# Experts' second products over four PSUM banks instead of three, with the turned routing scores sharing the bank of the turned rows

**Trace summary.** How to read it: one execution, slowest core, us unless ns; L and a number is a source line. 1 busy time by engine, 2 the same in 40 slices (tenths; PEclk the granted TensorE clock), 3 DMA queues, 4 the chain that set the end, 5 groups by cost and what they waited for, 6 DMA issues and landing times. The chain is left out here.

```text
span 5147.4 us, 91556 instructions
## 1 busy us (share of the span) xinstructions
PE 4691.5 (91%) x30810; PEld 4419.7 (86%) x30810; DVE 3364.0 (65%) x9549; ACT 2283.2 (44%) x6372; POOL 562.3 (11%) x530
## 2 busy tenths in 40 slices
PE   4775799899899989989989998998999699999999
PEld 4775599899889889989988998998999599999999
DVE  4555566666666766666666666676667477777776
ACT  2443555455555545545555555554554122222222
POOL 1122100000000000000000000000000133333333
PEclk8887799999999999999999999999999799999999
DMA  6452000000000000000000000000000100000000
GB/s 140 97 124 61 13 1 1 1 20 1 1 20 1 1 2 20 1 1 20 1 1 16 6 1 1 20 1 1 11 1 1 38 19 18 18 18 18 18 18 18
DMA packets 65157, 99.50 MB, mean 19 GB/s; under 512 B 3763, under 2 KB 60674, under 8 KB 61120
## 3 DMA queue, kind: packets, MB, share of 16 engines
q1 hardware_dynamic: 61312, 90.31, 7.0%
q0 software_dynamic: 944, 2.42, 0.3%
q10 hardware_dynamic: 2560, 2.36, 0.2%
HBM read 65.88 MB, written 29.20 MB: 18 GB/s over the span
## 5 line engine op out<-in xcount | busy, mean ns | idle before, releaser
L643 ACT ACTIVATE att_prob<-att_s,att_npeak 99x198 f32<-99x198 f32 x1536 | 640.1, 422 | 1221.4 <-DVE att_npeak L816 1175.5
L816 DVE TENSOR_REDUCE att_npeak<-att_s 99x2 f32<-99x396 f32 x768 | 436.0, 568 | 892.3 <-PE att_s L988 890.2
L971 PE MATMUL att_o<-att_probT,att_vx 99*96 99x198 f32 (+1 forms) x3072 | 683.2, 345 | 1.3 <-ACT att_probT L633 1.3
L988 PE MATMUL att_s<-att_kx,att_qx 96*99 96x198 f32 (+1 forms) x3072 | 657.4, 336 | 3.3 <-DVE att_xres L782 2.5
L1356 PE MATMUL ffn_y<-ffn_down,ffn_hidden 128*128 128x192 f32 x3564 | 634.8, 328 | 6.7 <-DVE ffn_acc L1268 4.8
L1356 PEld LDWEIGHTS ffn_y<-ffn_down,ffn_hidden 128*128 128x128 f32 x3564 | 585.6, 190 | 28.4 <-DVE ffn_acc L1268 27.4
L971 PEld LDWEIGHTS att_o<-att_probT,att_vx 99*96 99x96 f32 (+1 forms) x3072 | 509.5, 182 | 42.4 <-issue 32.7
L988 PEld LDWEIGHTS att_s<-att_kx,att_qx 96*99 96x99 f32 (+1 forms) x3072 | 517.1, 168 | 18.4 <-issue 4.4
L806 DVE TENSOR_SCALAR att_prob<-att_prob,att_total 99x198 f32<-99x198 f32 x1536 | 458.9, 342 | 26.9
L1134 POOL TENSOR_TENSOR ffn_hidden<-ffn_relu 128x384 f32<-128x384 f32 x462 | 379.4, 827 | 708.6 <-ACT ffn_relu L1163 400.2
L1163 ACT ACTIVATE ffn_relu<-ffn_h 128x384 f32<-128x384 f32 x231 | 113.3, 490 | 706.2 <-PE ffn_h L1345 705.9
(11 more groups left out here) (201 smaller groups left out, 9368.6 us busy)
## 6 DMA issues: line engine op xcount, KB each, us to landing
tok_pixels<-in_x SPq DMA_DIRECT2D x24, 1568.0 KB
ffn_hid<-hidden SPq DMA_DIRECT2D x34, 288.0 KB, 2.9
att_xres<-hidden SPq DMA_DIRECT2D x8, 1188.0 KB
hidden<-att_xres SPq DMA_DIRECT2D x8, 1188.0 KB
out_hidden<-ffn_acc SPq DMA_DIRECT2D x33, 288.0 KB, 2.3
hidden<-tok_rows SPq DMA_DIRECT2D x8, 1176.0 KB
att_oT<-in_L_attn_qkv_w ACTq DMA_DIRECT2D x1, 1536.0 KB, 11.4
tok_posb<-in_L_tok_pos_embedding POOLq DMA_DIRECT2D x1, 1176.0 KB, 42.6
```

What stands on the lines that cost most here:

```text
L643: ins = nc.scalar.activation(prob[:, i % 2, h, :], s_bank[i % 2][0:HALF, h * NTOK:(h + 1) * NTOK], ACT.Exp, bias=npeak[:, i % 2, h:h + 1], ...
L816: nc.vector.tensor_reduce(npeak[:, i % 2, :], s_bank[i % 2][0:HALF, 0:2 * NTOK].rearrange("p (h k) -> p h k", h=2), AX.X, ALU.max, negate= ...
L971: ins = nc.tensor.matmul(o_bank[j % 2][0:M, 0:NTOK], vx[:, p % 2, 2 * b + k, v0:v0 + M], probT[:, j % 2, k * NTOK:(k + 1) * NTOK], start=( ...
L988: ins = nc.tensor.matmul(s_bank[i % 2][0:HALF, h * NTOK:(h + 1) * NTOK], qx[0:K, p % 2, head, q0:q0 + HALF], kx[0:K, p % 2, head, b * NTOK ...
```

**Starting point.**

- median of 3 runs: 5148.42 us (5146.3 to 5152.68)
- profiled execution: 5149.14 us, span 5147.4 us
- PE busy: 4691.5 us (91%)
- PEld busy: 4419.7 us (86%)
- DVE busy: 3364.0 us (65%)
- ACT busy: 2283.2 us (44%)
- POOL busy: 562.3 us (11%)

**Reference program.**

```python
def _mlp(x, wfc, wproj):
    h = jnp.square(jax.nn.relu(x @ wfc))
    return h @ wproj
...
shared = _mlp(x, w_fc_sh, w_proj_sh)
logits = xf.astype(jnp.float32) @ router_w.T
scores = jax.nn.sigmoid(logits)
_, idx = jax.lax.top_k(scores + balance_bias, K)          # K = 2 of E = 8
tw = jnp.take_along_axis(scores, idx, axis=-1)
tw = tw / (tw.sum(-1, keepdims=True) + 1e-20)
combine = (jax.nn.one_hot(idx, E, dtype=tw.dtype) * tw[..., None]).sum(1)
h = jnp.square(jax.nn.relu(jnp.einsum('nc,ech->neh', xf, w1)))
y = jnp.einsum('neh,ehc->nec', h, w2)
routed = jnp.einsum('nec,ne->nc', y, combine)
return shared + routed.reshape(Bx, Tx, Cx)
```

**Change tried.** The nine times three y products of a block go round four banks, product number k*TB + t to bank (k*TB + t) % 4, where each tile t had its own. The wait before a product is for the sum of the product four before it, where it was for the one three before it; the first four of a block (first three, before) wait for all sums of the block before. The fourth bank is that of the turned routing scores, which are now turned into the first of the two banks of the turned rows. The numbers of matmuls, loads, waits and sums are the same.

```diff
--- before.py
+++ after.py
@@ -1020,6 +1020,7 @@
     MLPS = EXPERTS + 1
     HID = MLPS * DIM
     HT = (HID + 127) // 128
+    YB = 4
     with ExitStack() as ctx:
         m = Memory(nc, ctx, "ffn")
         hid = m.sb("hid", [128, 2, TB, DIM])
@@ -1046,8 +1047,7 @@
         top = m.sb("top", [128, TB, 1])
         t_bank = [m.bank(f"t{i}") for i in range(2)]
         h_bank = [m.bank(f"h{i}") for i in range(2)]
-        y_bank = [m.bank(f"y{i}") for i in range(3)]
-        r_bank = m.bank("r")
+        y_bank = [m.bank(f"y{i}") for i in range(YB)]
         w_in, router_in, w_made, ranks_made, hid_in = m.sem("w_in"), m.sem("router_in"), m.sem("w_made"), m.sem("ranks_made"), [m.sem(f"hid_in{i}") for i in range(2)]
         norm_made, turned, high_made, xT_made, dve_step = (m.sem("norm_made"), m.sem("turned"), m.sem("high_made"),
                                                            m.sem("xT_made"), m.sem("dve_step"))
@@ -1221,7 +1221,7 @@
 
                     if 0 in parts:
                         dve.wait_ge(routed, it + 1)
-                        step(nc.vector.tensor_scalar(expo[:, :, :], view(r_bank[:, :], [[128, TB], [1, EXPERTS]]), 1.0, None, ALU.add))
+                        step(nc.vector.tensor_scalar(expo[:, :, :], view(t_bank[0][:, :], [[128, TB], [1, EXPERTS]]), 1.0, None, ALU.add))
                         step(nc.vector.reciprocal(sc[:, :, :], expo[:, :, :]))
                         step(nc.vector.tensor_tensor(sb_[:, :, :], sc[:, :, :], const(bb[:, :]), ALU.add))
                     for part, cur, pick in ((1, sb_, first), (2, left, second)):
@@ -1259,7 +1259,7 @@
                     for t in range(TB):
                         n = it * TB * MLPS + k * TB + t
                         dve.wait_ge(down_done, n + 1)
-                        y = y_bank[t][:, 0:DIM]
+                        y = y_bank[(k * TB + t) % YB][:, 0:DIM]
                         if k == 0:
                             nc.vector.tensor_tensor(acc[:, s, t, :], y, hid[:, s, t, :], ALU.add).then_inc(summed, 1)
                         else:
@@ -1327,7 +1327,7 @@
                     pe.wait_ge(expo_made, k + 1)
                     for t in range(TB):
                         cols = slice(t * 128, (t + 1) * 128)
-                        ins = nc.tensor.transpose(r_bank[:, cols], odds[:, cols], ident[:, :])
+                        ins = nc.tensor.transpose(t_bank[0][:, cols], odds[:, cols], ident[:, :])
                     ins.then_inc(routed, 1)
 
                 def ups(k, numbers):
@@ -1351,9 +1351,9 @@
                     for t in range(TB):
                         n = it * TB * MLPS + k * TB + t
 
-                        pe.wait_ge(summed, (n - TB + 1 if k else it * TB * MLPS) + PRIMED)
+                        pe.wait_ge(summed, (n - YB + 1 if k * TB + t >= YB else it * TB * MLPS) + PRIMED)
                         for i, j in enumerate(parts):
-                            ins = nc.tensor.matmul(y_bank[t][:, 0:DIM], hidden[:, j, t * 128:(t + 1) * 128],
+                            ins = nc.tensor.matmul(y_bank[(k * TB + t) % YB][:, 0:DIM], hidden[:, j, t * 128:(t + 1) * 128],
                                                    down[:, e, i, :], start=(i == 0), stop=(i == len(parts) - 1))
                         ins.then_inc(down_done, 1)
 
```

**Predicted.** PE was taken to bound the experts' stage: 26.2 us of waits removed, less 3.7 us given back and 3 us remaining, leaves about 19 us. Forecast 5129.5 us, range 5124 to 5143 us.

**Effect.** New time over old: 0.9964, so close to no change.

The changed kernel takes 5125.26 us (median of 7 runs, 5123.22 to 5134.48) against 5146.3 us for the kernel before (median of 7 runs beside them). The ratio is 0.9964, with a 95% interval of 0.9954 to 0.9973: 0.36% less, about 18.5 us; the two medians lie 21.0 us apart. The profiled execution took 5123.73 us, and the granted clock of PE is 1.00 of full speed (2.4 GHz) from 4130 to 5100 us in both traces.

A forecast was written before the change was run, and what follows sets the result against it.

The forecast's parts named there:

- PE bounds the stage: Experts' stage: PE's weight loads run back to back except for 16.4 us before the first products and 26.2 us of waits.
- 26.2 us removed: Experts' stage: all 62 waits for DVE's sums, two in a block, go with four banks, 26.2 us.
- 3.7 us given back: Experts' stage: a group after a wait takes 1.92 us instead of 1.98, so 62 x 0.06 = 3.7 us return.
- About 0.1 us stays in each of 31 blocks: Second group that waited: PE arrives 0.34 us earlier, DVE does not; the second product still waits, 3 us in all.
- The shared bank costs nothing: Bank of turned rows and scores: no added wait, as its rows are read before the first products start.
- The way to the other side: Next relu or layer norm: PE meets DVE, waits change name, some 2 us extra hand-over, 5151 us; slower had chance 0.03.
- DVE's chain: Experts' stage, after the relu released at 4593.42: DVE works without waiting for PE; sums start at 4599.47 and 4603.52.

**Why the prediction was right in direction and size, and which steps missed.**

**The main cause.** PE makes the experts' second products in groups of three, nine groups to a block of 384 rows, and before each product it waits until DVE has summed an older one. Before the change this was the product three back, and PE stood still twice in a block, before the seventh and the eighth group, because DVE came late to the sums. With the wait moved to the product four back, PE goes on. The waits of the weight loads for a sum fell from 26.2 to 3.3 us between 4130 us and the end, and a block fell from 32.24 to 31.60 us. It is the distance of the wait and not the bank: with four banks but the wait for the sum three back, the kernel took 5150.86 us against 5149.51 before (ratio 1.0003), with both waits back at 0.34 and 0.40 us. It is DVE's lateness and not the waiting as such: with three banks and 1.87 us of routing left out of DVE's work in each block, no wait was left, a block took 31.50 us and the ratio was 0.9956.

**Point by point.**

- *PE bounds the stage, and two waits in a block are all that the change can take away.* Right. A block took 31.50 us both times that DVE was made early enough with three banks, by routing left out and by operands moved to PSUM, and no wait for a sum was left. The change came to 31.60.
- *26.2 us removed, 3.7 us given back, as a group after a wait runs faster (1.92 us instead of 1.98).* It holds: the waits shown fell by 26.2 - 3.3 = 22.9 us, while 31 blocks times 0.64 us are 19.8 us, so 3.1 us were given back.
- *About 0.1 us stays in each of 31 blocks, at the second product of the eighth group, 3 us.* The place was right and 3.3 us were measured, but the sum agrees by luck: the wait is 0.22 us in every other block and nothing in the rest. Two things were missed. The prediction had read one block, with waits of 0.34 and 0.40 us; the other kind has 0.34 and 0.61, as DVE there stands still 0.23 us more before the statistics. And it set the two waits against the time of a product alone, 0.66 us (1.98/3), where a group that no longer follows a wait also takes 0.06 us more, so that PE comes that much later. With both, an estimate from these rows is 0.34 + 0.40 - 0.66 - 0.06 = 0.02 us for the one kind and 0.34 + 0.61 - 0.66 - 0.06 = 0.23 us for the other.
- *The shared bank costs nothing.* Right: with the sharing alone and three banks for the second products, blocks took 32.11 and 32.36 us in turn, the kernel before being at 32.12 and 32.35.
- *The way to the other side, that PE running ahead meets DVE at the next relu or layer norm.* It did not happen. The gap before the first products stayed at 0.53 us a block, and no other wait of PE or its loads grew.
- *The time.* The terms add up to 19.5 us, the text says about 19, and 5129.5 us is 18.9 us less than 5148.42; the ratio of 0.9964 is 18.5 us of 5146.3. The median of 5125.26 us lies 4.2 us below the forecast: 2.1 us because the median of the kernel before went down from 5148.42 (3 runs) to 5146.3 (7 runs), and 2.1 us because the two medians lie 21.0 us apart.

**What the prediction took as given.** It read DVE's chain, from the relu after which it no longer waits for PE to the sums of the seventh group, as fixed work (10.10 us in the block shown, 10.31 in the other kind). It is not. POOL squares the relu's tiles, 0.83 us each. In the kernel before, two comparisons of 128 x 24 numbers on DVE take 0.83 us each and a product 0.73, each begun during such a square and ended within 0.05 us of its end, while like operations beside them take 0.18 us. With one operand of each read from PSUM, so that no more than one comes from SBUF, the operations took 0.18 us, no wait was left with three banks, and the kernel took 5123.64 us against 5149.76 (ratio 0.9953). So without these meetings of DVE and POOL there is no wait for the fourth bank to take away; the change leaves the meetings in place (the comparisons still take 0.83 us) and lets PE go on past them.

The Trainium skill states on the page "SBUF — State Buffer", section "Who interferes with whom", that a DVE instruction with two SBUF inputs contends with a GpSimd instruction that reads SBUF, that the port pair they share is an exclusive lock, and that the order of issue decides which of the two blocks. The rows agree: 0.83 us inside a square with two SBUF operands, 0.18 us with one. POOL began first in each of these meetings. At a place where DVE began first (0.17 us from 4600.45, the square at 4600.53) the square took 0.83 us like the others, so these rows don't show POOL held up.

**Where an expectation failed.** When DVE was made 0.63 us later to the sums that the first of the two waits is for, 0.63 us more a block was expected with three banks and about 0.6 with four, and 0.2 us were measured in both (32.45 and 31.80 us). The first wait grew as expected, to 1.00 us with three banks and to 0.31 with four. The second was gone: DVE now came to the product that had taken 0.73 us when POOL's square was over, and the product took 0.18. So three extra operations of 0.21 us cost a third of their length here, as they shortened one behind them. Whether the second wait would have stayed with four banks, had no square been near, is open.

**What to carry to other kernels.**

Where PE waits for a consumer that is late only now and then, by less than one product, one more buffer in the ring can take away nearly the whole of the waits (22.9 of 26.2 us here), and their sum in the weight loads' rows, less what the next group makes up, is the forecast. Read every kind of block, not one, when the loop is unrolled by two. And before a buffer is added, look why the consumer is late: an operation that takes 0.83 us where its like takes 0.18, and ends with an operation of POOL, points to a meeting of the two engines, and moving three small operands to PSUM won here as much (ratio 0.9953, a block of 31.50 us) as the fourth bank (0.9964, 31.60 us).

**What the runs showed of the hardware.**

That DVE is held up by POOL shows in the row of its operation as duration and not as idle time: 0.73 and 0.83 us for 24 numbers a partition, against 0.18. The sums, which read one operand from PSUM and one from SBUF, and the gate as a scalar, did not suffer: three of them took 1.07 us while a square was running (4475.84 to 4476.91, square from 4476.24) and 1.06 us with no square near. Reading a small operand from PSUM cost DVE nothing that can be seen, 0.18 us either way; a reduction that writes its result there took 0.186 us instead of 0.178. And a wait of PEld costs a little less than its row says: after 0.40 us of waiting the twelve loads took 1.92 us instead of 1.98.
